# Neighbourhood attention: the weighing turned round into four column tiles, a masked projection, full-height score products

## The chip, the cores and the metric

The kernel runs on one core of one Trainium2 chip. The metric is the device time of one execution in microseconds; the median of several runs is compared. A profile is one separate execution with the hardware profiler on; its span and its own time stand beside that median below.

## What is computed

`x` is an image batch of 8 x 128 channels x 56 x 56. The reference does two steps, each added to its input:

```
x = x + attention(layernorm over channels(x))    # 16 heads of 8 channels, 7 x 7 window
t = x as 25088 tokens of 128 channels
t = t + experts(layernorm(t))                    # 8 experts 128 -> 512 -> 128, the best 2 per token
```

In the attention each pixel's query is multiplied with the keys of a 7 x 7 neighbourhood (moved inwards at the border), a learned bias per head and offset is added, a softmax is taken over the 49 products, and the values are summed with these weights: `out = out + attn[..., t, None] * vac` over the 49 offsets. Then `y = out @ proj_w.T + proj_b`.

## The kernel before

**Tiling.** The attention goes over 56 *pairs* of strips (7 pairs an image; a strip is 4 rows of 56 pixels). A strip is 14 tiles of 4 x 4 pixels. A tile has 16 queries for each of 16 heads, 256 rows of (head, query), which make two blocks of 8 heads (128 rows each); its keys are the 10 x 10 pixels around it (`NKEY` = 100). A *unit* is two tiles, so four blocks; 7 units (`UNITS`) make a strip, 14 (`UPP`) a pair, 784 all. The query tensor `qexp` holds each head's 8 channels against zeros elsewhere, so that one product over the channels gives the scores of each head apart.

**One unit's way.** PE: `scores` (12 bf16 products, three for each block: high x high, high x low, low x high). DVE: `add_bias` (four reductions that add the bias and take the maximum). ACT: `exps` (four exponentials). PE: `transposes` (four, so that keys lie on the partitions). ACT: `t_evict` (copies them to `pt`). PE: `weigh` (four fp32 products: `pt` of a block, 128 columns, is stationary; 64 value channels and a column of ones move through it, so that each (head, query) row gets the values of all 8 heads of its block and the sum of its weights). DVE: `sums` (1 over the sum, 4 numbers a row), `own_head` (this factor put at the row's own head, 32 numbers), `pick` (256 numbers, times the factor, which is zero for foreign heads). POOL: `split_l` (the low half of the result). Once a strip PE folds the 128 rows of a block to 16 queries (`fold_heads`, 28 products of 16 columns), ACT copies (`o_evict`), PE projects (`proj`, one fp32 product of 224 columns), DVE adds bias and input (`add_res`).

**Order.** Every engine has a `body(I, J, par)` that is written out by hand: for each step m of 14 it does its part of pair J, of the preparation (A steps: means, variances, q, k, v) of pair I = J + 3 and of the routing (R steps) of pair J - 2. The lags `L_T, L_V, L_P, L_H, L_F` = 3 to 7 say how many steps behind the scores of a unit its later parts come: in step m PE issues scores of unit m, transposes of unit m - 3, weighing of unit m - 4, then A and R work, then fold and projection of a strip that is due (L594 to L608). Engines run their lists strictly in order and meet at counters: `scores` of a unit waits for `max_done` of the unit before (the score banks hold one unit), `weigh` for `om_done` of the unit two before. SP's list (L369 to L402) has loads and stores of a pair: `windows` fetch value rows, `spread_q` writes `qexp`, `load_res` fetches the input to add, `store_x1` writes the result.

**Row tiles.** In `scores` the two blocks of a tile use different halves of the 128 rows of the array, since a block's heads lie on 64 partitions only; each half writes its own PSUM bank.

After the attention a second part runs the experts (L1214 to L1414); the change does not touch it.

Of the kernel before, what the change touches and what calls it, by code (L numbers as in the profile page):

```python
# [22 lines left out]
BF16 = mybir.dt.bfloat16  # L23
FP16 = mybir.dt.float16
# [9 lines left out]
TS = 4  # L34
# [14 lines left out]
VW = 2 * 64 + 1  # L49
# [9 lines left out]
TURN = 128 + NQ + 8 + 128  # L59
# [17 lines left out]
L_T, L_V, L_P, L_H, L_F = 3, 4, 5, 6, 7  # L77
# [5 lines left out]
AVW = 66  # L83


def build(nc, x, qkv_w_t, rpb, proj_w_t, proj_b, w_router, w1, b1, w2, b2, cst, win, cst2, out):
# [9 lines left out]
    with ExitStack() as ctx:  # L96
# [21 lines left out]
        fold = cst_sb[:, 128:128 + NQ]  # L118
        own = cst_sb[:, 128 + NQ:128 + NQ + 8]
        avg = cst_sb[:, 128 + NQ + 8:TURN]  # L120
# [23 lines left out]
        def asb(name, shape, dt=FP32):  # L144
# [30 lines left out]
        rec = asb("rec", [128, 4])  # L175
        orec = asb("orec", [128, 4, 8])
        fold_b = asb("fold_b", [128, NQ], BF16)
        oml = asb("oml", [128, 2, UNITS, 4, 64], FP16)
        om = asb("om", [128, 2, UNITS, 4, 64])
        osb = asb("osb", [C, 2, STRIP])  # L180
# [33 lines left out]
        om_h = om[:].bitcast(BF16)[:, :, :, :, 1::2]  # L214
# [4 lines left out]
        ps_s = [bank[blk][:, 0:2 * NKEY].rearrange("p (t k) -> p t k", t=2) for blk in (0, 1)]  # L219
        ps_t = [bank[i] for i in (2, 3)]  # L220
        ps_val = [bank[i][:, 0:4 * AVW].rearrange("p (a k) -> p a k", a=4)[:, :, 0:64] for i in (4, 5)]
        ps_sum = [bank[i][:, 64:64 + 2 * 2 * AVW].rearrange("p (t c) -> p t c", t=2)[:, :, 0:2] for i in (4, 5)]
        ps_own = [bank[i][:, 320:352].rearrange("p (k h) -> p k h", k=4) for i in (4, 5)]
# [4 lines left out]
            x_in mean_done xc_done sq_done sub_done th_done oml_done  # L228
            var_done ve_done root_done spread_done xn_done q_done q_h q_out k_done k_h k_out v_done v_out v_store q_exp0 q_exp1
            v_in0 v_in1 s_done max_done exp_done t_done av_done rec_done orec_done om_done  # L230
            o_done o_out proj_done proj_out bias_out near_in0 near_in1 xres_in0 xres_in1 x1_store0 x1_store1
# [4 lines left out]
        with nc.Block() as block:  # L236
# [34 lines left out]
            FOLD, EVICT, PROJECT = UNITS - 1 + L_F, UNITS + L_F, UNITS + L_F + 1  # L271
# [30 lines left out]
            def _(sp):  # L302
# [66 lines left out]
                def body(I, J, par):  # L369
# [63 lines left out]
            def _(pe):  # L433
# [3 lines left out]
                pe.wait_ge(s["zeroed"], 2)  # L437

# [1046 lines left out]
```

## Time and profile before

| what | us |
|---|---|
| median of 3 runs | 2880.77 (2880.51 to 2890.62) |
| the profiled execution's own time | 2888.97 |
| its span | 2887.1 |
| attention, steady part, one pair (1600 us of it hold 637 units) | 35.2 |
| experts and output | from about 2140 to 2887 |

A busy time says how long an engine had an instruction in work; PE is matrix products, PEld the loading of the stationary operand, which overlaps them. "Granted clock" 1.00 is TensorE at 2.4 GHz, 0.50 at 1.2 GHz. A product's record is longer than the stretch by which it holds up the next one, so prices of PE are taken below from one start to the next.

### The profile page before, as it was taken

What the parts mean: (1) busy time and instruction counts of PE and PEld (TensorE: products, weight loads), DVE (VectorE), ACT (ScalarE), POOL (GpSimd) and SP (SyncE); (2) the same over time, 40 slices, a digit from 0 to 9 for tenths busy, and PEclk for the clock granted to TensorE, in tenths of its full rate; (3) what the DMA queues carried; (4) which work ended last, traced back from release to release, by engine and by line L of the source; (5) the groups of instructions that cost most, each with busy time, mean ns of one, the idle gap of its engine ahead of it and who ended that gap; (6) DMA issues with size and microseconds to landing.
All of it is one profiled execution on the core that took longest, in us unless ns stands there. A gap on an engine that the chain in (4) does not pass through costs nothing. (4 is left out here: it accounts for less than half of the span.)

```text
span 2887.1 us, 100193 instructions
## 1 busy us (share of the span) xinstructions
PE 2611.9 (90%) x31450; PEld 2177.2 (75%) x31451; DVE 2207.1 (76%) x11775; ACT 2095.4 (73%) x5724; POOL 1583.7 (55%) x2025
## 2 busy tenths in 40 slices
PE   3789999999999999999999999999939999999733
PEld 2578888888888888888888888888826666677522
DVE  2458888888888888888888888888758888888656
ACT  0358888888888888888888888888837777777500
POOL 2025555555555555555555555556657777777700
PEclk9689999999999999999999999999969999999955
DMA  2476665666666566666656656666475445445398
GB/s 46 105 138 127 130 133 128 134 131 133 132 134 132 130 131 130 130 131 134 132 128 128 129 128 129 133 130 128 108 134 124 116 117 118 114 118 114 91 277 243
DMA packets 713929, 377.36 MB, mean 131 GB/s; under 512 B 422528, under 2 KB 669984, under 8 KB 713504
## 3 DMA queue, kind: packets, MB, share of 16 engines
q1 hardware_dynamic: 660704, 235.97, 44.0%
q10 hardware_dynamic: 24192, 81.67, 8.6%
q0 software_dynamic: 28608, 54.48, 6.3%
q8 instruction: 214, 3.51, 0.6%
q14 instruction: 211, 1.73, 0.2%
HBM read 233.43 MB, written 98.11 MB: 115 GB/s over the span
## 5 line engine op out<-in xcount | busy, mean ns | idle before, releaser
L1060 ACT ACTIVATE pr<-sc,nmx 128x100 f32<-128x100 f32 x3136 | 921.6, 370 | 49.7 <-DVE nmx L681 49.0
L961 POOL TENSOR_TENSOR oml<-om 128x256 f16<-128x256 f32 x784 | 479.9, 612 | 768.2 <-DVE om L709 759.5
L536 PE MATMUL bank<-vwin,pt 100*128 100x65 f32 x6272 | 802.3, 271 | 6.5 <-issue 6.2
L536 PEld LDWEIGHTS bank<-vwin,pt 100*128 100x128 f32 x6272 | 770.5, 194 | 11.6 <-issue 6.8
L681 DVE CUSTOM_DVE_ANT_0 sc<-bank,near 128x100 f32<-128x100 f32 x3136 | 633.6, 257 | 182.9 <-PE bank L513 165.1
L1068 ACT ACTIVATE pt<-bank 100x512 f32<-100x512 f32 x784 | 460.8, 588 | 177.1 <-PE bank L522 168.1
L1404 ACT ACTIVATE work<-bank,b_sb 128x512 f32<-128x512 f32 (+1 forms) x735 | 436.7, 700 | 167.5 <-PE bank L1280 165.7
L1386 POOL DMA_INDIRECT yrows<-ye,meta x420 | 449.7, 1071 | 154.6 <-issue 109.8
L522 PE MATMUL bank<-cst_sb,pr 128*100 128x128 f32 x3136 | 509.9, 286 | 0.0
L929 POOL DMA_INDIRECT xrows<-rows,idx x448 | 433.9, 969 | 114.8 <-issue 74.5
L513 PE MATMUL bank<-kimg,held 64*128 64x100 bf16 (+1 forms) x9408 | 382.6, 214 | 56.8 <-DVE nmx L681 53.6
L513 PEld LDWEIGHTS bank<-kimg,held 64*128 64x128 bf16 (+1 forms) x9408 | 254.0, 95 | 170.0 <-issue 78.1
L1331 DVE TENSOR_TENSOR work<-work 128x512 bf16<-128x512 f32 x420 | 290.2, 691 | 103.4 <-ACT work L1404 93.8
L522 PEld LDWEIGHTS bank<-cst_sb,pr 128*100 128x100 f32 x3136 | 312.3, 129 | 75.3 <-ACT pr L1060 0.3
L709 DVE TENSOR_TENSOR om<-bank,orec 128x256 f32<-128x256 f32 x784 | 332.4, 424 | 26.7
L1280 PE MATMUL bank<-xT,held 128*128 128x512 bf16 x1260 | 291.3, 381 | 49.6 <-DMA xT<-xrows 41.8
L1294 PEld LDWEIGHTS bank<-held,work 128*128 128x128 bf16 x5040 | 290.1, 98 | 24.9 <-issue 0.5
L1294 PE MATMUL bank<-held,work 128*128 x5040 | 298.4, 219 | 0.0
L681 DVE DVE_READ_ACCUMULATOR2_ANT nmx<- 128x1 f32 x3136 | 259.4, 83 | 1.4
L1280 PEld LDWEIGHTS bank<-xT,held 128*128 x1260 | 115.2, 98 | 190.7 <-issue 65.8
L699 DVE TENSOR_TENSOR orec<-bank,rec 128x32 f32<-128x32 f32 x784 | 150.1, 191 | 27.2
L1314 PE MATMUL bank<-cst_sb,ys 112*128 112x112 f32 x224 | 56.5, 407 | 102.7 <-DVE ys L1360 102.7
(132 smaller groups left out, 2990.8 us busy)
## 6 DMA issues: line engine op xcount, KB each, us to landing
vwin<-v_pix SPq DMA_DIRECT2D x1120, 60.5 KB
near<-bias_rows ACTq DMA_DIRECT2D x112, 600.0 KB, 4.8
work<-yrows SPq DMA_DIRECT2D x112, 224.0 KB, 3.9
held<-qring SPq DMA_DIRECT2D x896, 14.0 KB
v_pix<-vrow SPq DMA_DIRECT2D x56, 225.8 KB
xin<-in_x SPq DMA_DIRECT2D x56, 224.0 KB
xres<-in_x SPq DMA_DIRECT2D x112, 112.0 KB
x<-xres SPq DMA_DIRECT2D x112, 112.0 KB
```

The source lines that it names most:

```text
L513: mm = pe.matmul(ps_s[blk][:, t, :], q_, kh_[rows_], start=n == 0, stop=n == 2)
L522: mm = pe.transpose(ps_t[m % 2][0:NKEY, k * 128:(k + 1) * 128], pr[:, ring(m, par), k, :], ident)
L536: mm = pe.matmul(bank[4 + m % 2][:, at:at + 65], pt[:, m % 2, 2 * t + blk, :], vwin[:, st, 2 * u + t, 64 * blk:64 * blk + 65], start=True, ...
L681: i = v.tensor_tensor_reduce(out=sc[:, ring(m, par), k, :], in0=ps_s[k % 2][:, k // 2, :], in1=near[:, st, ct, k, :], scale=-1.0, scalar=- ...
L929: g.indirect_dma_start(out=xrows, out_offset=bass.IndirectOffsetOnAxis(ap=idx[:, par, j, n:n + 1], axis=0), in_=rowsi[:, par, j, n, :], in ...
L961: g.tensor_tensor(oml[:, st, u], om[:, st, u], om_h[:, st, u], ALU.subtract).then_inc(s["oml_done"], 1)
L1060: i = a.activation(pr[:, r, k, :], sc[:, r, k, :], ACT.Exp, bias=nmx[:, r, k:k + 1], scale=-1.0)
L1068: i = a.activation(pt[:, m % 2].rearrange("p a q -> p (a q)"), ps_t[m % 2][0:NKEY, :], ACT.Copy)
L1280: mm = pe.matmul(ps_h[f][:, :], a_[:, w], xT[:, r % XR, part, :], start=n == 0, stop=n == 2)
L1294: mm = pe.matmul(o[:, g * C:(g + 1) * C], a_[:, slot, tok], b_[:, w], start=f == 0 and g == 0 and n == 0, stop=f == FC - 1 and g == 3 and ...
L1386: g.indirect_dma_start(out=yrows, out_offset=bass.IndirectOffsetOnAxis(ap=meta[:, r, q, 1:2].bitcast(U32), axis=0), in_=ye[:, r % XR, q, : ...
L1404: j = a.activation(h[:, slot], ps_h[f][:, :], ACT.Relu, bias=b1_sb[:, bass.ds(e * FC + f, 1)])
```

## The change

- `weigh` swaps its operands. The values become stationary: 32 channels (a group of 4 heads) of one tile, `vwin[..., 32g:32g+32]`; the weights `pt` of these 4 heads (64 columns) move. The result of group g goes to PSUM partitions 32g to 32g + 31, so to one of four column tiles of the array. Eight such products a unit, and four with a stationary block of ones (128 moving columns each) that give the sums of weights, spread over the 32 partitions of each group.
- DVE: `sums` takes the reciprocal of 128 x 128 numbers; `divide` is one product of 128 x 128 numbers into `on`. `own_head`, `pick` and POOL's `split_l` go.
- `fold_heads` and `o_evict` go. `proj` sums four fp32 products of 224 columns, one for each place of a head in its group, with the projection's weights masked once at the start (`proj_g`): rows of channels that belong to another place are zero, which drops the foreign heads.
- `scores` uses all 128 rows for each block, block by block; the four blocks of a unit share a bank and two units are buffered (`ps_s[m % 2]`), so it waits for `max_done` of the unit two before.
- A row of values is 128 numbers wide (129 before, with the ones); `a_v` on ACT is one copy instead of two. The strip's projection comes 13 steps after its first unit (15 before). On SP, `load_res(J, 0)` moves ahead of `spread_q(J + 1)`.

```diff
-L_T, L_V, L_P, L_H, L_F = 3, 4, 5, 6, 7
+L_T, L_V, L_P = 3, 4, 5
-            FOLD, EVICT, PROJECT = UNITS - 1 + L_F, UNITS + L_F, UNITS + L_F + 1
+            PROJECT = UNITS + L_P + 1
@@ SP body
                     windows(J, 1, tail and J == PAIRS - 1)
+                    load_res(J, 0)
                     if more:
                         spread_q(J + 1, 1 - par)
                     if not early(J, 1):
                         store_x1(J - 1, 1)
-                    load_res(J, 0)
@@ PE proj
-                    pe.wait_ge(s["o_out"], 2 * J + st + 1)
-                    pe.matmul(ps_o, proj_w_sb[:], osb[:, st], start=True, stop=True)\
-                        .then_inc(s["proj_done"], 1)
+                    pe.wait_ge(s["om_done"], UPP * J + UNITS * (st + 1))
...
+                    for h in range(GH):
+                        mm = pe.matmul(ps_o.rearrange("p (r t c) -> p r t c", r=TS, c=TS), proj_g[:, h, :],
+                                       on[:, st, :, h, :].rearrange("p t (r c) -> p r t c", c=TS),
+                                       start=h == 0, stop=h == GH - 1)
+                    mm.then_inc(s["proj_done"], 1)
@@ PE scores
-                    if m >= 1 or not (isinstance(J, int) and J == 0):
-                        pe.wait_ge(s["max_done"], UPP * J + m)
+                    if m >= 2 or not (isinstance(J, int) and J == 0):
+                        pe.wait_ge(s["max_done"], UPP * J + m - 1)
...
-                        for n, (qh_, kh_) in enumerate(((qexp_h, k_h), (qexp_h, k_l), (qexp_l, k_h))):
-                            for blk in range(2):
-                                rows_ = slice(64 * blk, 64 * blk + 64)
-                                q_ = qh_[rows_, par, st, tile, 8 * blk:8 * blk + 8, :].rearrange("p h q -> p (h q)")
-                                mm = pe.matmul(ps_s[blk][:, t, :], q_, kh_[rows_], start=n == 0, stop=n == 2)
+                        for blk in range(2):
+                            q_h, q_l = (half[:, par, st, tile, 8 * blk:8 * blk + 8, :].rearrange("p h q -> p (h q)")
+                                        for half in (qexp_h, qexp_l))
+                            for n, (a_, b_) in enumerate(((q_h, k_h), (q_h, k_l), (q_l, k_h))):
+                                mm = pe.matmul(ps_s[m % 2][:, 2 * t + blk, :], a_, b_, start=n == 0, stop=n == 2)
@@ PE weigh
+                    keys = pt[:, m % 2].rearrange("k (t b) q -> k t (b q)", t=2)
+                    o = bank[4 + m % 2]
                     for t in range(2):
-                        for blk in range(2):
-                            at = (2 * t + blk) * AVW - blk
-                            mm = pe.matmul(bank[4 + m % 2][:, at:at + 65], pt[:, m % 2, 2 * t + blk, :],
-                                           vwin[:, st, 2 * u + t, 64 * blk:64 * blk + 65], start=True, stop=True)
+                        for g in range(4):
+                            mm = pe.matmul(o[32 * g:32 * g + 32, t * 64:t * 64 + 64], vwin[:, st, 2 * u + t, 32 * g:32 * g + 32],
+                                           keys[:, t, 64 * g:64 * g + 64], start=True, stop=True)
+                    for g in range(4):
+                        mm = pe.matmul(o[32 * g:32 * g + 32, 128:256].rearrange("p (t k) -> p t k", t=2), ones_k[:],
+                                       keys[:, :, 64 * g:64 * g + 64], start=True, stop=True)
                     mm.then_inc(s["av_done"], 1)
-
-                def fold_heads(J, st):
...
@@ DVE
-                    v.reciprocal(rec[:].rearrange("p (t b) -> p t b", t=2), ps_sum[m % 2]).then_inc(s["rec_done"], 1)
+                    v.reciprocal(rec[:], ps_sum[m % 2]).then_inc(s["rec_done"], 1)
...
-                        v.wait_ge(s["o_done"], 2 * J + st - 1)
-                    v.tensor_tensor(om[:, st, u].rearrange("p a (h d) -> p a h d", d=HD),
-                                    ps_val[m % 2].rearrange("p a (h d) -> p a h d", d=HD),
-                                    orec[:].unsqueeze(3).to_broadcast([128, 4, 8, HD]), ALU.mult).then_inc(s["om_done"], 1)
+                        v.wait_ge(s["proj_done"], 2 * J + st - 1)
+                    v.tensor_tensor(on[:, st, 2 * u:2 * u + 2].rearrange("p t h q -> p (t h q)"), ps_val[m % 2], rec[:],
+                                    ALU.mult).then_inc(s["om_done"], 1)
```

## Rows read from the trace of the kernel before

**Rows 1.** Busy time by stretch: PE, PEld, DVE, ACT, POOL (instructions), clock, DMA share, GB/s

```profile
800.00:1200.00 400.00, 392.32 (x5070) 345.86 (x5069) 328.80 (x2215) 332.83 (x1009) 225.16 (x318) 1.00 0.63 130
1000.00:1035.20 35.20, 34.49 (x451) 30.36 (x448) 28.98 (x195) 29.37 (x90) 19.80 (x29) 1.00 0.57 123
```

**Rows 2.** The page's groups: line, engine, operation, count, busy us, mean ns, idle before

```profile
L513 PE MATMUL bank<-kimg,held 64*128 64x100 bf16 (+1 forms) x9408 | 382.6, 214 | 56.8 <-DVE nmx L681 53.6
L709 DVE TENSOR_TENSOR om<-bank,orec 128x256 f32<-128x256 f32 x784 | 332.4, 424 | 26.7
```

**Rows 3.** PE in time, two units in the steady part: start us, us, operation

```profile
1000.47 0.47 PE L513 MATMUL bank<-kimg,held 64*128 64x100 bf16 x12
1000.87 0.64 PE L522 MATMUL bank<-cst_sb,pr 128*100 128x128 f32 x4
1001.35 1.00 PE L536 MATMUL bank<-vwin,pt 100*128 100x65 f32 x8
1002.29 0.49 PE L513 MATMUL bank<-kimg,held 64*128 64x100 bf16 x12
1002.71 0.64 PE L522 MATMUL bank<-cst_sb,pr 128*100 128x128 f32 x4
1003.19 1.00 PE L536 MATMUL bank<-vwin,pt 100*128 100x65 f32 x8
1004.03 0.97 PE L456 MATMUL bank<-xin,cst_sb 128*128 128x448 f32 x2
1004.84 0.54 PE L494 MATMUL bank<-osb,proj_w_sb 128*128 128x224 f32 x2
1005.31 0.49 PE L513 MATMUL bank<-kimg,held 64*128 64x100 bf16 x12
```

**Rows 4.** PE in time, the experts' second product

```profile
2454.67 2.84 PE L1294 MATMUL bank<-held,work 128*128 x48
2457.45 2.76 PE L1280 MATMUL bank<-xT,held 128*128 128x512 bf16 x12
```

**Rows 5.** PE: eight loads of 112 fp32 columns, one moving column each; in time, then grouped

```profile
1008.89 0.90 PE L461 MATMUL bank<-cst_sb,sq 128*112 128x1 f32 x8
...
L461 PE MATMUL bank<-cst_sb,sq 128*112 128x1 f32 x360 | 40.4, 233 | 0.0
```

**Rows 6.** PE in time: first and last of 28 products of a fold, and the next

```profile
1016.29 0.17 PE L549 MATMUL bank<-fold_b,om 128*128 128x16 bf16 x1
...
1016.97 0.17 PE L549 MATMUL bank<-fold_b,oml 128*128 128x16 bf16 x1
1017.07 0.47 PE L513 MATMUL bank<-kimg,held 64*128 64x100 bf16 x12
```

**Rows 7.** DVE's groups by shape, 400 to 2000 us

```profile
L699 DVE TENSOR_TENSOR orec<-bank,rec 128x32 f32<-128x32 f32 x637 | 121.9, 191 | 22.1
L692 DVE RECIPROCAL rec<-bank 128x4 f32<-128x4 f32 x637 | 113.3, 178 | 0.4
L743 DVE TENSOR_TENSOR gap<-top 112x4 f32<-112x4 f32 x45 | 6.5, 145 | 0.0
```

**Rows 8.** ACT's and POOL's groups by shape, 400 to 2000 us

```profile
L961 POOL TENSOR_TENSOR oml<-om 128x256 f16<-128x256 f32 x637 | 389.9, 612 | 585.1 <-DVE om L709 577.5
L1075 ACT ACTIVATE osb<-bank 128x224 f32<-128x224 f32 x91 | 31.7, 349 | 0.0
```

**Rows 9.** SP's queue in time, one pair: start us, issuing us

```profile
1006.05 0.34 SPq L360 DMA_DIRECT2D x<-xres  x1
...
1013.16 1.56 SPq L348 DMA_DIRECT2D vwin<-v_pix  x2
1014.82 12.11 SPq L333 DMA_DIRECT2D held<-qring  x16
1026.98 0.47 SPq L360 DMA_DIRECT2D x<-xres  x1
1027.50 1.40 SPq L356 DMA_DIRECT2D xres<-in_x  x1
...
1035.89 0.43 SPq L323 DMA_DIRECT2D v_pix<-vrow  x1
1041.26 0.34 SPq L360 DMA_DIRECT2D x<-xres  x1
```

More of the change, by code:

```diff
@@ L117, in build @@
         ident = cst_sb[:, 0:128]
-        fold = cst_sb[:, 128:128 + NQ]
-        own = cst_sb[:, 128 + NQ:128 + NQ + 8]
-        avg = cst_sb[:, 128 + NQ + 8:TURN]
+        own = cst_sb[:, 128:128 + GH]
+        avg = cst_sb[:, 128 + GH:TURN]
         proj_w_sb = sb("proj_w_sb", [C, C])
@@ L605, in body @@
                         if J is not None:
-                            for d, step in ((FOLD, fold_heads), (PROJECT, proj)):
-                                if strip_ends(J, m, par, d):
-                                    step(*strip_ends(J, m, par, d))
+                            if strip_ends(J, m, par, PROJECT):
+                                proj(*strip_ends(J, m, par, PROJECT))
                 pairs(pe, body)
-                for m in range(L_F + 2):
+                for m in range(PROJECT - UNITS + 1):
                     for d, step in ((L_T, transposes), (L_V, weigh)):
@@ L630, in _ @@
                 v.wait_ge(s["cst_in"], 16)
-                v.tensor_copy(fold_b[:], fold)
-                for i in range(2):
-                    v.tensor_copy(ps_own[i], own.unsqueeze(1).to_broadcast([128, 4, 8]))
+                v.wait_ge(s["w_in"], 48)
+                v.tensor_tensor(proj_g[:], proj_w_sb[:].unsqueeze(1).to_broadcast([C, GH, C]),
+                                own.unsqueeze(2).to_broadcast([C, GH, C]), ALU.mult).then_inc(s["split_w"], 1)
                 v.wait_ge(s["c_small"], 32)
@@ L826, in _ @@
                 pairs(v, body)
-                for m in range(L_F + 2):
+                for m in range(PROJECT - UNITS + 1):
                     if m < L_P:
@@ L979, in _ @@
                 pairs(g, body)
-                for m in range(L_H):
-                    split_l(*back(PAIRS, m, PAIRS % 2, L_H))
                 places_ = sorted(SCATTERS)
@@ L1026, in a_v @@
                     a.wait_ge(s["v_done"], I + 1)
-                    if isinstance(I, int) and I == 0:
-                        a.wait_ge(s["pad_zero"], 2)
-                    else:
+                    if not early(I, 1):
                         a.wait_ge(s["v_store"], 16 * I)
-                    for blk in range(2):
-                        i = a.activation(vrow[:, :, 65 * blk:65 * blk + 64],
-                                         ps_a[0:HALF, :].rearrange("p (n c) -> p n c", n=NROW)[:, :, 64 * blk:64 * blk + 64],
-                                         ACT.Copy)
-                    i.then_inc(s["v_out"], 1)
+                    a.activation(vrow[:].rearrange("p n c -> p (n c)"), ps_a[0:HALF, :], ACT.Copy).then_inc(s["v_out"], 1)
                 def near_bias(J, st):
@@ L1069, in t_evict @@
                     i.then_inc(s["th_done"], 1)
-                def o_evict(J, st):
-                    a.wait_ge(s["o_done"], 2 * J + st + 1)
-                    if not (isinstance(J, int) and J == 0):
-                        a.wait_ge(s["proj_done"], 2 * J + st - 1)
-                    a.activation(osb[:, st].rearrange("p (r t c) -> p r t c", r=TS, c=TS),
-                                 ps_o.rearrange("p (t r c) -> p r t c", t=NTILE, r=TS), ACT.Copy)\
-                        .then_inc(s["o_out"], 1)
                 def turn_out(Q, par):
@@ L1143, in _ @@
                 pairs(a, body)
-                for m in range(L_F + 2):
+                for m in range(PROJECT - UNITS + 1):
                     if m < L_T:
```

91 lines of the change are left out of this document (30 added, 61 removed).

## The prediction

> **What bounds the kernel now.** First the table by stretch [rows 1]: in the steady attention PE is busy 392 of 400 us at granted clock 1.00, the 2.4 GHz level, DVE 329, ACT 333, POOL 225. One pair takes 35.2 us, of which DVE works 29.0 and ACT 29.4. Then PE in time [rows 3]: its products stand end to end. So what the change does to PE's list decides, as long as no other engine's list grows past PE's. Last the groups of the page [rows 2]: the one wait that PE loses time on is that of the scores for DVE's maximum, 53.6 us in all.
>
> I price PE from one start to the next [rows 3]. Scores take 1002.71 - 1002.29 = 0.42 us, transposes 0.48, weighing 0.84 if work on the whole array follows (1003.19 to 1004.03) and 0.94 if scores in row halves follow (1001.35 to 1002.29). The 0.10 between these is what it costs to change the division of the array. A unit alone is 0.42 + 0.48 + 0.94 = 1.84 us.
>
> **Scores.** Twelve products of 100 columns now overlap two by two. On full height each stands alone. The nearest row is the experts' second product, also bf16 with a new stationary block of 128 columns each time: 48 of 128 columns in 2457.45 - 2454.67 = 2.78 us [rows 4], so 0.058 each and 0.045 for 100 columns. Twelve make 0.54 us, 0.12 more than now.
>
> **Changes of division.** Now there are two a unit, into the row halves and out of them; the second lies in the 0.42. Afterwards scores and transposes share one division, but the weighing has its own, so there are again two, into the column tiles and out: 0.20 us at the price of [rows 3], beside the weighing's own time. In units with A or R work the change back is now paid after that work, later right after the weighing; the count is the same. The trace shows no column tile: the bounds are 0 and, twice the shown price, 0.4 us a unit; I take 0.20. The Trainium skill, page TensorEngine Tiling (Array Packing), section Key Properties, says that a new tiling mode, unlike a new tile, drains the engine; the 0.94 against 0.84 agrees, and it speaks against a third mode, not against this count.
>
> **Weighing.** Each fp32 product is two instructions, since the trace has 8 where the code has 4 [rows 3]. The projection has two of 224 columns in 1005.31 - 1004.84 = 0.47 us, less 0.10 for the change that follows: 0.185 each, 0.83 ns a column. A product of 64 moving columns then streams twice 0.053 us, one of 128 twice 0.106. The new list is 8 of the first and 4 of the second, 1.70 us of streaming if nothing overlaps; now it is 0.84. What overlaps is the question. The row halves show that different parts of the array do run side by side: 12 score products start within 0.49 - 0.214 = 0.28 us [rows 2, 3], half of 12 x 0.045. But in the new list the two halves of one fp32 product use the same column tile and stand next to each other. If PE starts in order, the second half waits for the first, and only then may the next tile's first half start, beside it. Each product then holds up the list by one half: 8 x 0.053 + 4 x 0.106 = 0.85, and 0.106 for the last half's own streaming: 0.95 us. I take this: [rows 3] shows nothing that starts out of its order. The lower bound is four tiles fully side by side, 1.70 / 4 = 0.42. Between them lies what loading allows: 8 loads of 112 fp32 columns take (0.90 - 0.233) / 7 = 0.095 us each where nothing else limits [rows 5], so 0.027 for 32 columns in proportion, and 24 loads one after the other 0.66 us.
>
> A unit becomes 0.54 + 0.48 + 0.95 + 0.20 = 2.17 us, 0.33 more; 784 units [rows 2] make +259 us.
>
> The Trainium skill, TensorE: Matmul & The Clock Gate, Part 3, says that matmuls start and end strictly in program order; by that rule the 0.95 stands, and [rows 3] agrees. The same section measures 2.38 times for three column tiles, with one instruction in each tile; no run here shows a column tile yet.
>
> **Fold and projection.** Out go 28 fold products at 0.025 (1016.29 to 1016.97 for 27 steps [rows 6]), 0.70 us, and the 0.37 of the old projection. In come eight halves of 224 columns, 8 x 0.185 = 1.48. That is +0.41 a strip, for 112 strips +46 us. The new projection waits for the division of the strip's last unit, which DVE does two steps earlier (step 11 against 13); behind the wait the next scores are queued. Two steps of 2.17 us cover it as long as DVE is not behind.
>
> **The score wait.** With two units buffered the 53.6 us [rows 2] go: DVE may then be a whole step late, and the waits for it are under 1 us each. What is late next is DVE's own chain, below.
>
> **DVE.** Out go 0.178 + 0.191 + 0.424 = 0.793 us a unit [rows 2, 7]. In comes a product of 128 numbers: from 32 numbers at 191 ns and 256 at 424 the slope is 1.04 ns, so 0.29 us. The reciprocal of 128 numbers is not in the trace. Of 4 numbers it takes 178 ns. If only the start is dearer, it is 178 + 124 x 1.04 = 307 ns. If its fixed part is that of the products that also read PSUM, 191 - 32 x 1.04 = 158, a number costs (178 - 158) / 4 = 5 ns and 128 cost 0.80 us. If the fixed part is that of the small SBUF product (145 ns for 4, so 141), a number costs 9.25 ns and 128 cost 1.33 us. I take 0.80: same source and width. DVE then works 29.0 + 14 x (0.80 + 0.29 - 0.79) = 33.2 us a pair, with two gaps of 0.03 us a unit behind its own counters 34.0. PE needs 35.2 + 251 / 56 = 39.7, so this lies beside PE's work. The chain from the weighing to `om_done` grows from 0.79 to 1.09 us; the weighing that needs it comes a step of 2.17 us later.
>
> **The rest** hides or is once. ACT loses two copies of 0.349 a pair and a part of `a_v`; POOL loses 14 x 0.612 us a pair [rows 8]; neither bounds. The mask of the projection and a few constants are about 1 us at the start, uncovered; the end gains two steps, some 4 us; I count both as nothing. On SP `load_res` now stands before the 16 writes of `spread_q` and waits for the store issued at the head of the list, which is some 8 us old by then (1006.05 to 1014.8); SP ends its list at 1035.89 and then waits until 1041.26 [rows 9], so 1 to 2 us more in front of `spread_q`, and in front of the later `windows`, fall into that gap. If it were full, each us would cost a us a pair, 56 in all.
>
> **Sum.** 259 + 46 - 54 = +251 us. The profiled execution took 2888.97, 8 us over the median of the runs shown; I add the sum to the median: 2881 + 251 = 3132, said as 3130. For this case alone, with the in-order weighing between 0.85 and 1.05 us and changes of division at 0.06 to 0.12 each, 3040 to 3200.
>
> **Rivals.**
> - *Four tiles side by side, loads one after the other.* The weighing is 0.66 instead of 0.95, -227 us: 2881 + 24 = 2905. For it: the row halves overlap at almost no cost. Against it: two halves on one tile next to each other.
> - *Loads overlap too; faster than before.* The weighing is 0.42, -415 us, so PE's sum would be -164. DVE then decides: 34.0 us a pair against 35.2, -67 us: 2814. It holds only where the weighing is below about 0.63 us (there PE's sum is zero) and the reciprocal is not above about 0.9 us, where DVE alone needs 35.2. Against it: in [rows 5] loads follow each other without overlap.
> - *DVE becomes the bound.* At 1.33 us a reciprocal DVE works 29.0 + 14 x 0.83 = 40.6, with gaps 41.4 us a pair, +6.2 x 56 = +350: 3230. It decides from about 1.2 us on, where DVE passes PE's 39.7, whatever the column tiles do. For it: 178 ns for four numbers is 33 more than a product of four. The Trainium skill, VectorE: DVE Perf Modes, section on the fixed hardware budget, says that the reciprocal divides iteratively with a repeat count of 8; read as 8 cycles of the 0.96 GHz that it states for each number it would give an estimate of about 1.2 us; the row of 4 numbers fits that as well as 5 ns.
> - *The column tiles do not overlap at all*, so the weighing is 1.70 us: +588 us more, 3720. Against it: the overlap of the row halves.
>
> **Chances.** Forecast 0.48; tiles side by side 0.12; faster 0.10; DVE 0.20; no overlap 0.10. The range leaves out the last and the faster case, 0.20 in all: from 2870, a little under the second case, to 3280, over the DVE case. A measurement of this kernel can tell about 0.5%, 14 us, from no change. Faster by more: the case at 2814 and a little of the one at 2905, 0.12. Within it: half of the one at 2905, 0.06. Slower: 0.82.
>
> **What would show it.** In the changed kernel's trace: scores start to transposes start 0.54 us; weighing start to next start about 1.05 (0.76 or 0.5 in the overlapping cases, 1.8 without overlap); eight projection products in 1.5 us; no fold; no PE wait for the maximum; reciprocal 0.80 (0.3 to 1.33); DVE idle some 5 us a pair if PE decides, PE idle before the weighing or the projection if DVE does; granted clock still 1.00. I am wrong if the two halves of a product do not hold up the next tile, or if PE no longer stands end to end. I count on the granted clock staying at the 2.4 GHz level of [rows 1].

## The result and the profile after

The changed kernel takes 2965.81 us (median of 4; 2964.5 to 2968.21), the kernel before, on the same chip, 2882.36 (2880.51 to 2890.62). The ratio is 1.0285 [1.0263, 1.0306], so +83 us. The forecast was +251. The sign and the range were right; the size and the engine that decides were not, so the sign came right for another reason than the one forecast. Differences in us between two kernels are, below, the difference of their ratios times 2882.

Busy time by stretch, as in [rows 1] (columns: PE, PEld, DVE, ACT, POOL with instructions, granted clock, DMA share, GB/s):

```profile
400.00:2000.00 1600.00, 1505.30 (x26914) 1198.04 (x26911) 1465.25 (x7751) 1258.63 (x3703) 487.49 (x604) 1.00 0.57 124
800.00:1200.00 400.00, 377.00 (x6746) 299.92 (x6744) 366.81 (x1943) 314.81 (x927) 121.68 (x150) 1.00 0.57 123
```

PE was busy 392 of 400 us and is now busy 377; DVE went from 329 to 367, POOL from 225 to 122. The clock stayed at 1.00. No engine is full any more.

DVE's groups, 400 to 2000 us (busy us, mean ns; then idle time before them and what ended it):

```profile
L684 DVE RECIPROCAL rec<-bank 128x128 f32<-128x128 f32 x604 | 575.6, 953 | 0.2
L673 DVE CUSTOM_DVE_ANT_0 sc<-bank,near 128x100 f32<-128x100 f32 x2412 | 485.1, 257 | 58.5 <-PE bank L517 48.7 <-issue 2.7 <-ACT pr L1025 1.9
L693 DVE TENSOR_TENSOR on<-bank,rec 128x128 f32<-128x128 f32 x603 | 175.8, 292 | 20.8
L659 DVE TENSOR_TENSOR kimg<-bank,kimg 128x448 f16<-128x448 f32 x43 | 26.9, 625 | 19.4 <-ACT kimg L994 19.4
L700 DVE SCALAR_TENSOR_TENSOR xres<-bank,proj_b_sb,xres 128x224 f32<-128x224 f32 x86 | 38.5, 447 | 14.4 <-PE bank L496 14.2
```

The new reciprocal takes 953 ns and is DVE's largest group. 603 units lie in 1600 us, against 637 before: a pair takes 1600 / 603 x 14 = 37.15 us, against 35.17. Of it DVE works 1465.25 / 603 x 14 = 34.0 us and PE 34.9. The idle times of the groups above, 113 us of the 135 that DVE is idle, show where most of DVE's other 3.1 us a pair go: it waits for the scores, for its own counter between the reciprocal and the product, for ACT and for the projection.

PE in time, two units and the projection, as in [rows 3] and [rows 6]:

```profile
1011.34 0.79 PE L517 MATMUL bank<-kimg,held 128*128 128x100 bf16 x12
1011.97 0.60 PE L526 MATMUL bank<-cst_sb,pr 128*100 128x128 f32 x4
1012.50 0.43 PE L541 MATMUL bank<-pt,vwin 100*32 100x64 f32 x16
1012.74 0.40 PE L544 MATMUL bank<-pt,ones_k 100*32 100x128 f32 x8
1013.08 0.80 PE L517 MATMUL bank<-kimg,held 128*128 128x100 bf16 x12
1013.72 0.60 PE L526 MATMUL bank<-cst_sb,pr 128*100 128x128 f32 x4
1015.08 0.43 PE L541 MATMUL bank<-pt,vwin 100*32 100x64 f32 x16 [0.76 <-DVE on L693]
1015.30 0.43 PE L544 MATMUL bank<-pt,ones_k 100*32 100x128 f32 x8
...
1018.96 1.78 PE L496 MATMUL bank<-on,proj_g 128*128 128x224 f32 x8
1020.58 0.60 PE L517 MATMUL bank<-kimg,held 128*128 128x100 bf16 x9
```

From start to start the first unit has 0.63 us for scores, 0.53 for transposes, 0.24 + 0.34 for the weighing: 1.74 us, shorter than the 1.84 of before [rows 3]. Sixteen halves of a value product, each with a record of some 0.22 us, stand in 0.43 us, and the products with the ones start 0.24 us after the first of them. Read one by one in the trace, the sixteen start in fours: four within 0.02 us, the next four 0.06 to 0.08 us later, the last one 0.21 us after the first. In the second unit PE stands 0.76 us, since DVE has not yet emptied the bank. The page's groups over the whole execution, as in [rows 2]:

```profile
L517 PE MATMUL bank<-kimg,held 128*128 128x100 bf16 (+1 forms) x9408 | 616.7, 215 | 19.8 <-DVE nmx L673 14.8
L541 PE MATMUL bank<-pt,vwin 100*32 100x64 f32 x12544 | 339.2, 225 | 115.1 <-DVE on L693 88.2
```

PE's wait for the maximum fell from 53.6 [rows 2] to 14.8 us, and a wait of 88.2 us for DVE's product stands in the weighing in its place.

### The profile page after: what moved, and what is told of

Its sections match the earlier page's. It is cut to its first block and busy times, and to the rows that moved or that the text cites. A ratio compares the mean times of both kernels' runs of the same rounds, so it can differ in the third digit from the quotient of the medians.

```text
span 2962.7 us, 117619 instructions
## 1 busy us (share of the span) xinstructions
PE 2597.1 (88%) x41426; PEld 2019.7 (68%) x41531; DVE 2496.1 (84%) x10989; ACT 2085.0 (70%) x5556; POOL 1106.3 (37%) x1241
## 5 line engine op out<-in xcount | busy, mean ns | idle before, releaser
L684 DVE RECIPROCAL rec<-bank 128x128 f32<-128x128 f32 x784 | 747.1, 953 | 0.7
L517 PE MATMUL bank<-kimg,held 128*128 128x100 bf16 (+1 forms) x9408 | 616.7, 215 | 19.8 <-DVE nmx L673 14.8
L517 PEld LDWEIGHTS bank<-kimg,held 128*128 128x128 bf16 (+1 forms) x9408 | 536.9, 98 | 130.7 <-issue 101.2
L526 PE MATMUL bank<-cst_sb,pr 128*100 128x128 f32 x3136 | 472.3, 273 | 0.0
L541 PE MATMUL bank<-pt,vwin 100*32 100x64 f32 x12544 | 339.2, 225 | 115.1 <-DVE on L693 88.2
L541 PEld LDWEIGHTS bank<-pt,vwin 100*32 100x32 f32 x12544 | 222.3, 109 | 271.3 <-issue 199.3
L1233 PE MATMUL bank<-xT,held 128*128 128x512 bf16 x1156 | 268.1, 381 | 71.8 <-DMA xT<-xrows 42.2
L544 PE MATMUL bank<-pt,ones_k 100*32 100x128 f32 x6272 | 325.8, 273 | 0.0
L693 DVE TENSOR_TENSOR on<-bank,rec 128x128 f32<-128x128 f32 x784 | 228.6, 292 | 27.0
L927 POOL TENSOR_TENSOR rstd<-ve,powc 112x4 f32<-112x4 f32 x56 | 58.1, 1037 | 422.6 <-DVE ve L639 422.6
```

Source lines behind the costliest of these rows:

```text
L517: mm = pe.matmul(ps_s[m % 2][:, 2 * t + blk, :], a_, b_, start=n == 0, stop=n == 2)
L526: mm = pe.transpose(ps_t[m % 2][0:NKEY, k * 128:(k + 1) * 128], pr[:, ring(m, par), k, :], ident)
L541: mm = pe.matmul(o[32 * g:32 * g + 32, t * 64:t * 64 + 64], vwin[:, st, 2 * u + t, 32 * g:32 * g + 32], keys[:, t, 64 * g:64 * g + 64], st ...
L684: v.reciprocal(rec[:], ps_sum[m % 2]).then_inc(s["rec_done"], 1)
L1233: mm = pe.matmul(ps_h[f][:, :], a_[:, w], xT[:, r % XR, part, :], start=n == 0, stop=n == 2)
```

## Experiments

The theories at the outset. First: PE's list came out about as long as before, and DVE now sets the pace through its reciprocal. The rivals: PE's own list got longer, by the score products on full height above all; or SP's new order or the transfers. Where the expectations use letters, these are A, B and C. Each ratio is to the kernel before on the same chip.

**A copy for the reciprocal.** DVE copies the 128 x 128 sums, and the values are multiplied with the sums, not with their reciprocals.

```diff
-                    v.reciprocal(rec[:], ps_sum[m % 2]).then_inc(s["rec_done"], 1)
+                    v.tensor_copy(rec[:], ps_sum[m % 2]).then_inc(s["rec_done"], 1)
```

> The changed kernel with the reciprocal of 128 x 128 numbers replaced by a plain copy of the same numbers (the weighted values are multiplied with the sums instead of divided; all else stays). Theory A, DVE sets the pace: in the changed kernel DVE works 34.0 us of a pair's 37.2 and PE's list is 34.6 us without its waits. The copy should take about 0.28 instead of 0.95 us, DVE falls to about 24.6 us a pair, PE becomes the bound at 34.6 and the time falls by 2.6 x 56 = 143 us to about 2825. Theory B, PE's list sets the pace and its gaps are divisions and queue changes: no change, 2966 within 15. Theory C, SP's queue (load_res ahead of spread_q) or the transfers: no change either, 2966 within 15.

Measured: 2869.88 us, ratio 0.9941 [0.9923, 0.9959]. That is 0.0344 x 2882 = 99 us less than the changed kernel. DVE's group, then the stretch:

```profile
L684 DVE COPY rec<-bank 128x128 f32<-128x128 f32 x634 | 181.1, 286 | 0.4
```

```profile
400.00:2000.00 1600.00, 1565.32 (x28256) 1249.54 (x28251) 1192.91 (x8144) 1325.00 (x3889) 512.24 (x634) 1.00 0.58 130
```

953 - 286 = 667 ns a unit are gone, and the whole loss with them: DVE's reciprocal is shown to be what costs the time, and neither B nor C, which foresaw no change, can be the cause of the loss. The gain ends at 99 us, where 143 were expected, because PE, busy 1565 of 1600, then decides again. With 634 units in 1600 us a pair takes 35.3 us: PE's changed list is about as long as the old one at 35.2.

**DVE's order.** The reciprocal and the product move ahead of the four reductions of their step.

```diff
-                            add_bias(J, m, par)
                             if old:
                                 sums(*old)
                             if old:
                                 divide(*old)
+                            add_bias(J, m, par)
```

> The changed kernel with DVE's order in a step turned round: reciprocal and division of the old unit first, then the bias and maximum of the new one. No work is added or taken. Theory A, DVE sets the pace and loses its 3 us a pair because PE stands at the weighing for om_done and so issues the next scores late: the division is there 0.8 us earlier, PE's waits at the weighing go, DVE runs through at about 34.8 to 35.5 us a pair, and the time falls by 1.7 to 2.4 x 56 to between 2830 and 2870. Theory B or C: no change, 2966 within 15. If the maximum then comes too late for the exponentials, slower, up to 3050.

Measured: 2922.16 us, 1.0122 [1.0104, 1.0141]: 47 us won, where 96 to 136 were expected. One row of the waits (us in all, times, longest) in this kernel, and the same in the changed one, 400 to 2000 us:

```profile
ACT pr L1025 <- DVE nmx L673: 214.7, 311, 1.6
```

```profile
ACT pr L1025 <- DVE nmx L673: 58.0, 57, 1.6
PE bank L541 <- DVE on L693: 65.8, 143, 0.8
```

PE no longer waits for the product (0.4 us against 65.8), but ACT waits for the maxima, 157 us more. The order moves a wait from one customer of DVE to another. Here DVE is busy 1487 of 1600 us, more than in the changed kernel: it was never full there.

**The old kernel with the new score products.** The kernel before, with full-height scores and two units buffered, and all else as it was.

```diff
-                    if m >= 1 or not (isinstance(J, int) and J == 0):
-                        pe.wait_ge(s["max_done"], UPP * J + m)
+                    if m >= 2 or not (isinstance(J, int) and J == 0):
+                        pe.wait_ge(s["max_done"], UPP * J + m - 1)
...
-                                mm = pe.matmul(ps_s[blk][:, t, :], q_, kh_[rows_], start=n == 0, stop=n == 2)
+                                mm = pe.matmul(ps_s[m % 2][:, 2 * t + blk, :], a_, b_, start=n == 0, stop=n == 2)
```

> The kernel before with one part of the change alone: scores on all 128 rows, two units buffered. Theory A: a score product of 100 columns costs 0.052 us in any division, twelve 0.63 instead of 0.42; but no division changes any more, 0.10 less at the weighing and about 0.04 at the transposes: a unit 1.84 becomes 1.91, 784 x 0.07 = +55, the wait for the maximum goes, -54: 2882 within 20. Rival, the price that the prediction took from the experts (0.045 a product): a unit 1.83, so -8 - 54: 2820. Second rival, scores as in the changed kernel are what made it slower: 2950 or more.

Measured: 2921.93 us, 1.0119 [1.0089, 1.0149], +34 us, between the first and the third expectation: the part alone is a loss. PE in time:

```profile
1002.40 0.79 PE L513 MATMUL bank<-kimg,held 128*128 128x100 bf16 x12
1003.03 0.60 PE L522 MATMUL bank<-cst_sb,pr 128*100 128x128 f32 x4
1003.46 1.00 PE L536 MATMUL bank<-vwin,pt 100*128 100x65 f32 x8
1004.30 0.80 PE L513 MATMUL bank<-kimg,held 128*128 128x100 bf16 x12
1004.94 0.60 PE L522 MATMUL bank<-cst_sb,pr 128*100 128x128 f32 x4
1005.95 0.29 PE L536 MATMUL bank<-vwin,pt 100*128 100x65 f32 x1 [0.41 <-DVE om L709]
```

Scores take 0.63 us, transposes 0.43, weighing 0.84, without any change of division: 1.90 against 1.84, 0.06 x 784 = +47 us. The 53.6 us of waiting that should pay for it [rows 2] did not all come back: at 1005.95 PE waits for `om` instead. Over the whole execution 14.6 us of waiting for the maximum are left and 21.0 for `om` have come, so 18 us are won, and 47 - 18 = 29 of the 34 us are accounted for.

**The changed kernel with the old score products** (row halves, one unit buffered): the same diff, the other way round.

> The changed kernel with the scores back in row halves and one unit buffered, the rest of the change stays. PE's list gets shorter by about 0.2 us a unit. Theory A, DVE sets the pace: little change, 2966 within 25, since DVE's work stays at 34 us a pair; PE idles more. Theory B, PE's list sets the pace: 784 x 0.2 = 157 us less, about 2810. If the single score bank now couples PE and DVE step by step: slower, 3000 to 3100.

Measured: 2941.31 us, 1.0186 [1.0168, 1.0204], 29 us less than the changed kernel. The stretch, and the wait that is back:

```profile
400.00:2000.00 1600.00, 1479.29 (x27372) 1046.48 (x27370) 1488.32 (x7889) 1269.89 (x3768) 496.22 (x615) 1.00 0.57 126
```

```profile
PEld bank L517 <- DVE nmx L673: 124.2, 302, 1.0
```

Scores take 0.42 us there instead of 0.63 and the transposes behind them 0.57 instead of 0.53, so PE's list is 0.17 us a unit shorter; with 784 units that would be 133 us if PE decided, and 29 came. Had DVE decided alone, none would have come. What is shown is in between: neither list is full (PE 1479, DVE 1488 of 1600), and a shorter list on one engine is worth a part of itself.

**Why a score product takes 0.052 us and not 0.045.** The first experiment's kernel, with the 100 keys read as one row of 100 instead of ten rows of 10; they are then the wrong keys.

```diff
-[list(half.ap[0]), [W, KW], [1, KW]])
+[list(half.ap[0]), [1, NKEY]])
```

> As the run with the copy for the reciprocal (PE sets the pace there, 35.3 us a pair), and the moving keys of a score product are 100 numbers in a row instead of 10 rows of 10 (so the wrong keys). Theory: the 0.052 us of a score product, in the row halves too, is the reading of ten short rows; in one row it streams at the price of the experts' product, 0.045, twelve take 0.54 instead of 0.63, and the time falls by 784 x 0.09 = 70 us against that run, to about 0.970 of the kernel before. Rival: the 0.052 is the load of a new stationary block of 128 columns; then nothing moves, 0.994.

Measured: 2838.34 us, 0.9838 [0.9815, 0.986], some 30 us less than with the copy alone. PE in time:

```profile
1001.45 0.71 PE L517 MATMUL bank<-kimg,held 128*128 128x100 bf16 x12
1002.00 0.60 PE L526 MATMUL bank<-cst_sb,pr 128*100 128x128 f32 x4
```

Twelve take 0.55 us, 0.046 each, the price of [rows 4]. The price is right for one run of columns; reading ten short rows costs 0.63 - 0.55 = 0.08 us a unit. The time moved by less than 784 x 0.08 = 63 us, since other waits took a part.

**Do two halves on one column tile hold up the next tile?** The kernel with the copy, group by group: both value products of a group, four halves on one tile in a row, before the next group.

```diff
-                    for t in range(2):
-                        for g in range(4):
+                    for g in range(4):
+                        for t in range(2):
```

> As the run with the copy for the reciprocal, and the eight value products are issued group by group (both tiles of a group one after the other, so four halves on one column tile in a row) instead of tile by tile. If PE starts strictly in the order of the program, only the last half of a group can lie beside the first of the next: from the first value product to the first product with ones about 0.7 us instead of 0.25, and 784 x 0.45 = +350 us. If each column tile has a sequence of its own, so that a waiting tile holds up no other: 0.25 as now, time as the run with the copy, 0.994. If the halves of neighbouring products are merely dealt out before the run, four products at a time: something between, about 0.45 and +150 us.

Measured: 2878.52 us, 0.9974 [0.9959, 0.9989], some 10 us more than with the copy alone. PE in time:

```profile
1001.70 0.45 PE L541 MATMUL bank<-pt,vwin 100*32 100x64 f32 x16
1001.95 0.42 PE L544 MATMUL bank<-pt,ones_k 100*32 100x128 f32 x8
```

Still 0.25 us. If a half that waits for its tile held up all behind it, three of four halves would wait: this is the assumption of the forecast, and it falls. The starts come in fours here too, within a four 13 ns apart instead of the 7 ns of the changed kernel, so the build had not made one order of the two.

**All eight value products on one column tile.** The kernel with the copy; all groups go to partitions 0 to 31, so the values of the other groups are lost. Loads, sizes and counts are the same.

```diff
-                            mm = pe.matmul(o[32 * g:32 * g + 32, t * 64:t * 64 + 64], vwin[:, st, 2 * u + t, 32 * g:32 * g + 32],
+                            mm = pe.matmul(o[0:32, t * 64:t * 64 + 64], vwin[:, st, 2 * u + t, 32 * g:32 * g + 32],
```

> The kernel with the copy in place of the reciprocal (about 2870 us, 35.3 us a pair), with all eight value products of a unit sent to the same column tile (partitions 0 to 31), so the values of the other groups are lost. Sizes, loads and counts are as there. Theory: the 16 halves are cheap because four column tiles work side by side; on one tile each streams its 64 columns alone, 0.053 us at the price of the projection, so from the first value product to the first product with the ones it takes 0.85 us instead of 0.25, a unit 0.60 more, a pair 8.4, the whole about +470: 3300 to 3380 us. Rival: such small products are cheap wherever they go and PE only takes about 15 ns to start each: 0.25 us stays and the time is 2850 to 2890.

Measured: 3306.36 us, 1.1474 [1.1454, 1.1494], 0.1533 x 2882 = 442 us more than with the copy alone. PE in time:

```profile
1002.04 0.60 PE L526 MATMUL bank<-cst_sb,pr 128*100 128x128 f32 x4
1002.57 1.03 PE L541 MATMUL bank<-pt,vwin 100*32 100x64 f32 x15
1003.38 0.31 PE L544 MATMUL bank<-pt,ones_k 100*32 100x128 f32 x3
1003.43 0.22 PE L541 MATMUL bank<-pt,vwin 100*32 100x64 f32 x1
1003.49 0.38 PE L544 MATMUL bank<-pt,ones_k 100*32 100x128 f32 x5
1003.80 0.95 PE L458 MATMUL bank<-cst_sb,sq 128*112 128x1 f32 x8
```

From the first to the last start of sixteen halves it is now 0.86 us, 0.057 each: close to the price of streaming 64 columns that the prediction took from the projection (0.053). On four tiles it is 0.21 us from the first to the last. So the tiles do run beside each other, four halves in the time of one. And the third and fourth lines show starts out of order: three products with the ones, by the code on other tiles, start before the last value half, which stands ahead of them in the code. The trace speaks for the engine as the cause, and not the build: the code puts the signal that ends the weighing on its last product, and in each of the 513 units that lie whole in 400 to 2000 us one half with the ones starts after the half that carries this signal (1003.60 against 1003.53 in the unit shown). "Strictly in order" in the description of the kernel does not hold for PE's products on different column tiles.

**The weights divided before they are transposed.** DVE sums the rows of the weights (4 numbers a row), takes 4 reciprocals, POOL multiplies; the products with the ones go, and DVE copies the values.

```diff
-                    v.reciprocal(rec[:], ps_sum[m % 2]).then_inc(s["rec_done"], 1)
+                    v.tensor_reduce(rsum[:, r], pr[:, r], AX.X, ALU.add).then_inc(s["sum_done"], 1)
...
+                    v.reciprocal(rec[:, r], rsum[:, r]).then_inc(s["rec_done"], 1)
...
+                    g.tensor_tensor(pr[:, r], pr[:, r], rec[:, r].unsqueeze(2).to_broadcast([128, 4, NKEY]), ALU.mult)\
+                        .then_inc(s["nrm_done"], 1)
```

> The changed kernel, divided earlier: DVE sums the exponentials of each row (four sums of 100) and takes the reciprocal of 128 x 4 numbers, POOL multiplies the exponentials with it before the transposes, and the products with ones go; DVE only copies the weighted values. DVE: reciprocal 0.95 and product 0.29 out, sum of 400 about 0.57, reciprocal 0.18, copy 0.28 in, about 31 us a pair. PE: the products with ones out, 0.22 us a unit, about 32 us a pair. POOL gets about 0.95 us a unit. Theory (DVE set the pace, PE's own list was about as long as before): 32 to 33 us a pair, 2.5 x 56 = 140 below the kernel before, 2720 to 2760. Rival: POOL's longer chain holds up the transposes or its port slows DVE: 2850 to 3000.

Measured: 2846.79 us, 0.9863 [0.9846, 0.988]. It beats both kernels, by 39 and 122 us, though 140 below the kernel before were expected. Groups, 400 to 2000 us, then the stretch, then PE in time:

```profile
L681 DVE TENSOR_REDUCE rsum<-pr 128x4 f32<-128x400 f32 x644 | 364.1, 565 | 40.7 <-ACT pr L1045 35.5
L767 DVE TENSOR_TENSOR rows<-rows,eg 112x4 f32<-112x4 f32 x46 | 100.2, 2178 | 1.6
```

```profile
400.00:2000.00 1600.00, 1457.70 (x23556) 1199.90 (x23551) 1439.53 (x8920) 1334.14 (x3951) 1071.88 (x1287) 1.00 0.60 132
```

```profile
1003.66 0.43 PE L542 MATMUL bank<-pt,vwin 100*32 100x64 f32 x16
1004.02 0.81 PE L518 MATMUL bank<-kimg,held 128*128 128x100 bf16 x12
```

The reduction takes 0.565 us a unit. A small product of DVE, 0.48 us in the kernel before and 0.17 in the changed one, takes 2.18 here, that is 1.7 us a pair more than before. In 43 of 46 cases it runs beside POOL's new product (0.86 us) and POOL's next one, `rows` (1.17), and ends just behind that. No engine is busy over 1458 of 1600. The weighing without the products with the ones takes 0.36 us to the next scores, where sixteen halves take 0.25 to the next product on their tiles: 0.11 us are the change of division on the way out.

**The same with the old score products** (row halves, one unit buffered).

> As the early division, with the scores back in row halves and one unit buffered. PE's list falls by a further 0.2 us a unit, to about 29.5 us a pair; DVE, 31 us, then sets the pace if the single score bank costs nothing: 31.5 to 32, 2680 to 2720. If the single bank couples PE and DVE step by step: 33 to 34.5, no better than the early division alone, 2760 to 2850.

Measured: 2863.72 us, 0.9907 [0.9873, 0.9941]: no better. Its granted clock in the steady part is 0.94 and in the kernels above 1.00, so this run doesn't price the score products.

**The same with the copy of the values ahead of the reductions.**

```diff
+                            if old:
+                                keep(*old)
                             add_bias(J, m, par)
...
-                            if old:
-                                keep(*old)
```

> The version with the weights divided before the transposes (2847 us, 34.8 us a pair), with DVE's copy of the values moved ahead of the four reductions of its step. In that version PE waits 88.8 us of 1600 for this copy, 1.9 us a pair. If the order of DVE's list is what makes it late, that wait goes and a pair takes 33.0 to 34.0 us: 2740 to 2800 us. Rival: the reductions, now later, make ACT wait longer for the maximum, as when the division stood first, and the pair stays above 34.4: 2825 us or more.

Measured: 2852.37 us, 0.9886 [0.9871, 0.9902], so nothing won. The waits, 400 to 2000 us, first in the version that divides early, then here:

```profile
ACT pr L1045 <- DVE nmx L671: 97.3, 96, 1.4
PE bank L542 <- DVE on L699: 88.8, 98, 1.3
PE bank L542 <- ACT pt L1053: 1.9, 5, 0.7
```

```profile
ACT pr L1045 <- DVE nmx L671: 123.0, 97, 2.4
PE bank L542 <- ACT pt L1053: 45.0, 85, 0.9
PE bank L542 <- DVE on L699: 13.7, 43, 0.8
```

PE's wait for DVE fell from 88.8 to 13.7 us, and 43 of these 75 us came back behind ACT, which itself waits 26 us more for the maxima, as in the second experiment. What sets the 34.8 us of these versions, in which every engine has slack, stays open.

**The sums from ACT.** The version that divides early, with the sums taken along with the exponentials.

```diff
-                            i = a.activation(pr[:, r, k, :], sc[:, r, k, :], ACT.Exp, bias=nmx[:, r, k:k + 1], scale=-1.0)
+                            i = a.activation(pr[:, r, k, :], sc[:, r, k, :], ACT.Exp, bias=nmx[:, r, k:k + 1], scale=-1.0,
+                                             accum_out=rsum[:, r, k:k + 1])
```

> The version with the weights divided before the transposes (2847 us, 34.8 us a pair), with the sums of the weights taken by ACT beside its exponentials instead of by DVE's own reduction of 565 ns a unit. DVE loses 7.9 us a pair. If reading the sum out costs ACT nothing, the engines work at most 32 us a pair and the late waits on DVE go: 33 to 34 us a pair, 2740 to 2800. Rival: reading it out costs ACT what it costs DVE in its own reductions, 83 ns each, 4.6 us a pair; ACT then works 33.8 us a pair and takes DVE's place: 2830 us or more.

Measured: 2923.38 us, 1.0144 [1.0125, 1.0163]. ACT's new group:

```profile
L1035 ACT ACTIVATION_READ_ACCUMULATOR pr<-sc,nmx 128x1 f32 x2464 | 487.6, 198 | 0.0
```

Reading a sum out costs ACT 198 ns, more than twice the 83 of DVE: 4 x 14 x 0.198 = 11.1 us a pair. Busy 1478 of 1600 us, ACT takes the place of DVE. The granted clock in the steady part is 0.96 here, so a part of the loss may be PE's.

**The start.** The kernel before, with one counter split, so that POOL's first transfer no longer waits for DVE's filling of the ones column.

```diff
-                v.memset(vrow[:, :, 64:65], 1.0).then_inc(s["pad_zero"], 1)
+                v.memset(vrow[:, :, 64:65], 1.0).then_inc(s["ones_set"], 1)
...
-                g.wait_ge(s["pad_zero"], 2)
+                g.wait_ge(s["pad_zero"], 1)
```

> The kernel before, with one change at the start alone: DVE's filling of the ones column in the value rows counts on a counter of its own, so that POOL's first transfer waits for POOL's own zeroed table only. In before POOL stands until 16.1 us for that filling, in the changed kernel until 6.8, and PE's first product that needs POOL starts at 33.1 against 23.9 us. The steady pair costs the change +1.95 us x 56 = +109 us while the whole lost 83, so 26 us must have been won elsewhere. Theory: all of it comes from this start, the 9 us themselves and the higher granted clock of the first pairs: 2882 - 26 = about 2856 us. First rival: only the 9 us: about 2872. Second rival: the first pairs wait for something else anyway and nothing is won: 2877 to 2887.

Measured: 2875.97 us, 0.997 [0.9958, 0.9982]: 9 us won, as by the first rival. POOL in time, in the kernel before and in the changed one:

```profile
16.14 0.79 POOL L899 DMA_DIRECT2D pad<-in_rpb  x1 [9.59 <-DVE vrow L626]
```

```profile
6.76 0.79 POOL L880 DMA_DIRECT2D pad<-in_rpb  x1 [0.32 <-POOL pad L878]
```

The change removes the ones column and with it this wait. The prediction did not see it. In its first pairs the changed kernel also shows the higher clock. 100 to 200 us, before and changed:

```profile
100.00:200.00 100.00, 89.97 (x882) 76.90 (x884) 51.49 (x348) 56.74 (x173) 18.39 (x29) 0.74 0.63 121
```

```profile
100.00:200.00 100.00, 88.15 (x1507) 69.01 (x1505) 78.47 (x391) 65.31 (x192) 4.70 (x7) 0.93 0.69 138
```

With the earlier start alone the clock there is 0.83. A part of this is only that the work comes earlier: PE stands 16.5, 16.9 and 14.8 us for the first maximum, until 100.1 us in the kernel before, 90.8 with the earlier start and 90.6 in the changed kernel, and the level of 0.50 (1.2 GHz) is granted from 87 to 131 us, from 77 to 117 and from 81 to 94. After 400 us the kernel before has 106 units behind it, the one with the earlier start 112, the changed one 111: it leads by 5 units, 13 us, in spite of its longer pair. From there on 673 units, 48.1 pairs, cost it 48.1 x 1.98 = 95 us: +82, about the +83 measured. Why the low level is shorter in the changed kernel is not settled, nor whether it always is: these are single executions, and over a whole execution the mean clock of the kernel before goes from 0.947 to 0.959 in others of 2877 to 2896 us (2882.58 us was measured at 0.952 and at 0.958), that of the changed kernel from 0.958 to 0.960.

## Why the prediction was wrong, and where it was right

- **Weighing, the step that failed.** The prediction took 0.95 us, by the assumption that two halves on one column tile hold up the next tile. Measured are 0.58 us to the next start, 0.10 of it the change of division: 0.48. By itself this term was 0.47 x 784 = 368 us too high, more than the whole forecast. Group by group it stays as short, and on a single tile it shows the full streaming price, so the tiles' overlap is shown, and the in-order model is refuted. The lower bound, 0.42, was near the value to take, and the row halves, which the prediction had as evidence for it [rows 2, 3], outweigh [rows 5]: those loads all go to the whole array. The Trainium skill, TensorE: Matmul & The Clock Gate, Part 3, says that matmuls start in program order; for products on different column tiles the run on one tile differs, by the three early starts at 1003.38 and by the half that starts at 1003.60, after the one with the last product's signal.
- **Score products**, predicted 0.54, are 0.63: the price of [rows 4] is that of contiguous columns. [rows 3] had a nearer one: five steps between pairs in 0.28 us are 0.055 a pair of products, of the same ten short rows.
- **Changes of division** cost 0.20 in all, as predicted: transposes 0.53 against 0.43 without a change, 0.10, and 0.11 on the way out, by the version without the products with the ones. The 0.48 from [rows 3] held some of the old change, so that the sum was 0.05 too high.
- **Unit.** 0.63 + 0.53 + 0.58 = 1.74, not 2.17. With 784 units that is -78 us instead of +259.
- **Projection.** 1.62 us for eight halves against 1.48: +62 instead of +46 for 112 strips. Their moving numbers lie in rows of 4, those of the old projection in one row of 224; no run tests whether this is the cause. The cover held: its wait for the last division is not among PE's.
- **The score wait** was to give 54 us and gave 39 (53.6 to 14.8), but 88 came up at the weighing.
- **Reciprocal.** 0.80 predicted, 0.953 measured, (953 - 178) / 124 = 6.25 ns a number, between the prediction's 5 and 9.25. The product of 128 numbers is 0.292 against 0.29. The Trainium skill, VectorE: DVE Perf Modes, section on the fixed hardware budget, gave an estimate of 1.2 us when its repeat count of 8 was read as 8 cycles a number; by the 0.96 GHz of that page the trace's 6.25 ns are 6.
- **DVE's list.** 34.0 us a pair busy against 33.2 predicted. The reciprocal adds 0.153 x 14 = 2.1; the rest came out 1.3 shorter. Of this 0.75 are two small products that ran beside POOL's `split_l` and now do not: `hot` fell from 663 to 225 ns, `rows` from 479 to 167.
- **What decides, the second step that failed.** With the measured prices, and the score wait gone as forecast, PE's sum is -78 + 62 - 54 = -70 us. That is the rival in which loads overlap too, and its condition, a reciprocal not above 0.9 us, just failed. So DVE matters, far below the 1.2 us that the prediction named, since that bound was computed against a PE list 4.5 us too long. But the rival's price is wrong as well. It let the longest list set the pace: 34.0 us a pair. DVE's list is 34.0, PE's not above the 35.3 that the kernel with the copy needs, and the measured pair is 37.15, longer than either. That DVE's work costs it is shown by the copy. That two nearly full engines wait for each other in every step is read from the waits of both; the reordering and the old score products, each worth a part of the gap, agree, but no run gave the two engines more room between them, such as a third bank, so this part stays argued. One more thing is open: -70 us would be 33.9 us a pair for PE, and the kernel with the copy needs 35.3. PE's idle time there is 0.8 of the difference; the rest was not traced.
- **The sign** came right by luck: the change is slower, but not because PE's list grew. By the measured prices it is 78 - 62 = 16 us shorter, and with the copy a pair takes as long as before; the loss comes with the longer reciprocal.
- **SP, ACT and POOL**: as predicted, they hide; of PE's idle time before products in the steady part, ACT ends 1.3 us and SP none. The 9 us of the start were missed.

## What to carry to other kernels

Before an engine's list is summed, ask for each product which part of the array it uses: here products on different column tiles overlapped in both orders tried, and products on one tile did not. When a change brings two engines to over nine tenths of the pair, the longer list is a lower bound and not the time; here 2 us a pair lay above it. A softmax sum that is spread over the columns to make one product wide turns a reciprocal of 4 numbers into one of 128; dividing earlier, while it is still 4, which also saves the products with the ones, was worth 122 us against the changed kernel and 39 against the kernel before.

## What the runs showed of the hardware

- Sixteen fp32 halves of 64 columns on four column tiles start within 0.21 us, on one tile within 0.86; while one tile is behind, products on other tiles start ahead of their order (three of them at 1003.38 us).
- A change between the whole array and column tiles costs 0.10 us on the way in and 0.11 on the way out.
- A bf16 product of 100 moving columns costs 0.046 us from one row of 100, 0.052 from ten rows of 10.
- DVE's reciprocal costs 6.25 ns a number, 953 ns for 128; a copy of the same data 286.
- ACT's read-out of an accumulated sum takes 198 ns, DVE's 83.
- A DVE product of 112 x 4 numbers took 0.17 us with POOL idle, 0.48 beside POOL's `split_l` and 2.18 beside two POOL products of 0.86 and 1.17 us.
- The granted clock of 100 to 200 us was 0.74, 0.83 and 0.93 in single executions of three kernels, and in the steady part it was 0.94 and 0.96 in two versions that divide early and 1.00 in all other kernels. No run tells why.
